# Bias as one row, leading products of ones, transposes one group ahead, four product buffers

### What does this kernel compute?

```python
def _L0_attn_ref(y_de, Wq, bq, Wk, bk, Wv, bv):
    c, t, e = y_de.shape                      # 16, 256, 128
    mask = jnp.tril(jnp.ones((t, e), dtype=y_de.dtype), k=-1)
    x = (y_de * mask).reshape(c, t, HEADS, PER_DIM)   # 16 heads of 8
    q = x @ Wq.T + bq
    k_ = x @ Wk.T + bk
    v = x @ Wv.T + bv
    scores = jnp.einsum('cthd,ctgd->cthg', q, k_) * (1.0 / e ** 0.5)
    attn = entmax15(scores, axis=-1)          # sort of 16, threshold, square
    out = jnp.einsum('cthg,ctgd->cthd', attn, v)
    return out.reshape(c, t, e)
...
x = _layernorm(x + _L0_attn_ref(x, ...), axis=-1)
x = _layernorm(x + _L0_ffn_ref(x, ...), axis=-1)      # 6 layers: windowed attention, FFN
x = _layernorm(x + _L1_attn_ref(x, ...), axis=-1)     # rotary attention
x = _layernorm(x + _L1_ffn_ref(x, ...), axis=-1)      # attention, experts
```

### What was edited?

The bias is fetched as one row of 384 instead of being spread over 128 partitions, and ahead of the weight. PE's program begins with 12 products of a 128x128 tile of ones with itself, whose results are overwritten; they wait only for the tile of ones. The transposed x goes to two PSUM banks in turn, and the transpose of the next group is issued ahead of the weight product of this one; ACT's copies follow the same order. The products of DVE use four buffers instead of three.

```diff
--- before.py
+++ after.py
@@ -148,16 +148,17 @@
     ORDER = EARLY + tuple(j for j in range(CH) if not j % HALVES)
     SCORE_FOLDS = {ORDER[0]: 0, ORDER[1]: 0, ORDER[2]: 1, ORDER[3]: 3}
     MIX_FOLDS = {ORDER[0]: 0, ORDER[1]: 0, ORDER[2]: 1, ORDER[3]: 2}
-    BUFFERS = 3
+    BUFFERS = 4
+    WARM = 12
     SCALE = 0.5 / float(E) ** 0.5
     QKV = 3 * E
     R = CH * H
     with Core(nc, "mix") as m:
         ident = first["ident"]
         own = lambda name, table, source, shape: Tables(m, name, a, {table: (source, shape, F32, False)})
-        weight, masking, biases = own("weight", "w", "mix_w", [QKV]), own("masking", "mask", "mix_mask", [E]), Tables(m, "biases", a, {"bias": ("mix_bias", [QKV], F32, True)})
+        weight, masking, biases = own("weight", "w", "mix_w", [QKV]), own("masking", "mask", "mix_mask", [E]), m.sb("bias", [QKV])
         counts = Tables(m, "counts", a, {"inv_count": ("inv_count", [G], F32, True), "neg_count": ("neg_count", [G], F32, True)})
-        w, mask, bias, invk, negk = weight["w"], masking["mask"], biases["bias"], counts["inv_count"], counts["neg_count"]
+        w, mask, bias, invk, negk = weight["w"], masking["mask"], biases, counts["inv_count"], counts["neg_count"]
         ones = m.sb("ones", [P])
         runs = m.sb("runs", [R, G])
         xm = m.sb("xm", [CH, E])
@@ -172,12 +173,12 @@
         mv = m.sb("mv", [CH, 2])
         veps = m.sb("veps", [CH])
         rstd = m.sb("rstd", [CH])
-        xT_ps = m.ps("xT_ps", [CH, P])
+        xT_ps = [m.ps(f"xT_ps{i}", [P]) for i in range(2)]
         qkv_ps = [m.ps(f"qkv_ps{j}", [512]) for j in range(CH)]
         S_ps = [bank[:, 0:G * H] for bank in qkv_ps]
         o_ps = [bank[:, 0:E] for bank in qkv_ps]
 
-        early_landed, late_landed = m.sem("early_landed"), m.sem("late_landed")
+        early_landed, late_landed, bias_landed = m.sem("early_landed"), m.sem("late_landed"), m.sem("bias_landed")
         ones_made, runs_made, half_made = m.sem("ones_made"), m.sem("runs_made"), m.sem("half_made")
         folds = sum(SCORE_FOLDS.values()) + sum(MIX_FOLDS.values())
         SORT, STEPS = 32, 10
@@ -219,11 +220,18 @@
         @block.scalar
         def _(act):
             first.fetch(act)
-            for table in (weight, biases, masking, counts):
+            act.dma_start(bias[0:1, :], a["mix_bias"].unsqueeze(0)).then_inc(bias_landed, 16)
+            for table in (weight, masking, counts):
                 table.fetch(act)
+
+            def keep_xT(n):
+                act.wait_ge(*xT_made(0, n + 1))
+                nc.scalar.copy(xT[:, ORDER[n], :], xT_ps[n % 2][:]).then_inc(xT_kept.sem, 1)
+
+            keep_xT(0)
             for n, j in enumerate(ORDER):
-                act.wait_ge(*xT_made(0, n + 1))
-                nc.scalar.copy(xT[:, j, :], xT_ps[:, j, :]).then_inc(xT_kept.sem, 1)
+                if n + 1 < CH:
+                    keep_xT(n + 1)
                 act.wait_ge(*qkv_made(0, n + 1))
                 nc.scalar.copy(qkv[:, j, :], qkv_ps[j][:, 0:QKV]).then_inc(qkv_kept.sem, 1)
             for n, j in enumerate(ORDER):
@@ -240,17 +248,26 @@
         @block.tensor
         def _(pe):
             mm = nc.tensor.matmul
-            biases.wait(pe)
             pe.wait_ge(ones_made, 1)
+            for n in range(WARM):
+                mm(qkv_ps[n % CH][:, 0:P], ones[:], ones[:], start=True, stop=True)
+            pe.wait_ge(bias_landed, 16)
             for j in ORDER:
                 mm(qkv_ps[j][:, 0:QKV], ones[0:1, :], bias[0:1, :], start=True, stop=False)
             first.wait(pe)
-            for n, j in enumerate(ORDER):
+
+            def flip_x(n):
+                j = ORDER[n]
                 if j in EARLY:
                     pe.wait_ge(early_landed, 16)
                 else:
                     pe.wait_ge(*masked(0, 1))
-                nc.tensor.transpose(xT_ps[:, j, :], X[:, j, :] if j in EARLY else xm[:, j, :], ident[:]).then_inc(xT_made.sem, 1)
+                nc.tensor.transpose(xT_ps[n % 2][:], X[:, j, :] if j in EARLY else xm[:, j, :], ident[:]).then_inc(xT_made.sem, 1)
+
+            flip_x(0)
+            for n, j in enumerate(ORDER):
+                if n + 1 < CH:
+                    flip_x(n + 1)
                 if n == 0:
                     weight.wait(pe)
                 pe.wait_ge(*xT_kept(0, n + 1))
```

### What did one profiled run look like?

The page is one execution under the profiler, slowest core; times in us unless marked ns, Lnnn a source line. Parts: engine busy times, 40 slices in busy tenths (PEclk is TensorE's granted clock), DMA queues, the critical chain, the costliest instruction groups (busy, mean ns, idle before and its releaser), DMA issues. The chain is left out here.

```text
span 789.3 us, 16995 instructions; the slowest of 8 cores (785.0 to 789.3 us)
## 1 busy us (share of the span) xinstructions
PE 638.3 (81%) x6061; PEld 409.8 (52%) x6096; DVE 608.1 (77%) x1302; ACT 488.5 (62%) x1045; POOL 442.8 (56%) x516
## 2 busy tenths in 40 slices
PE   5605569999999999999999999995356968796894
PEld 2405336665656566666656565653233535563563
DVE  2799489898998989898988998876678565653445
ACT  1120269797887879797979788773245736463220
POOL 4000598988879797979797887951263142500000
PEclk9956789999999999999999999999657989898798
DMA  5800001010500051032105010010050000000000
GB/s 127 233 15 1 0 2 49 1 48 7 180 26 26 24 163 48 2 102 85 49 1 167 20 50 24 25 32 18 10 169 1 2 0 2 1 1 2 0 1 13
DMA packets 34386, 34.10 MB, mean 43 GB/s; under 512 B 6528, under 2 KB 26752, under 8 KB 34304
## 3 DMA queue, kind: packets, MB, share of 16 engines
q1 hardware_dynamic: 33440, 32.49, 14.4%
q10 hardware_dynamic: 864, 0.54, 0.2%
HBM read 21.75 MB, written 0.26 MB: 28 GB/s over the span
## 5 line engine op out<-in xcount | busy, mean ns | idle before, releaser
L808 POOL TENSOR_TENSOR stack_t<-stack_qc,stack_sinq 128x256 f32<-128x256 f32 x192 | 147.0, 787 | 49.6 <-ACT stack_qc L846 49.6
L802 POOL TENSOR_TENSOR stack_rn<-stack_ss,all_neg_half 128x8 f32<-128x8 f32 x96 | 162.3, 1690 | 12.5 <-DVE stack_ss L1043 12.5
L915 PE MATMUL stack_q_ps<-early_wqk,stack_XT 128*128 128x512 f32 x192 | 106.1, 639 | 1.6 <-DVE stack_qk L1062 1.6
L861 ACT COPY early_QT<-stack_tr_ps 64x256 f32<-64x256 f32 x192 | 70.6, 367 | 44.4 <-PE stack_tr_ps L927 39.3
L1043 DVE TENSOR_REDUCE stack_ss<-stack_sq 128x8 f32<-128x512 f32 x96 | 65.0, 677 | 8.6 <-ACT stack_sq L842 8.6
L927 PEld LDWEIGHTS stack_tr_ps<-all_first_ident,stack_qk 128*128 128x128 f32 x384 | 44.9, 143 | 49.1 <-DVE stack_qk L1062 28.2
L842 ACT ACTIVATE stack_sq<-stack_q_ps 128x512 f32<-128x512 f32 x96 | 58.3, 607 | 18.7 <-PE stack_q_ps L915 18.7
L927 PE MATMUL stack_tr_ps<-all_first_ident,stack_qk 128*128 128x128 f32 x384 | 60.9, 282 | 9.9 <-DVE stack_qk L1062 8.3
L940 PE MATMUL stack_s_ps<-early_KT,early_QT 128*64 128x64 f32 x1536 | 55.3, 225 | 10.6 <-ACT early_KT L863 6.8
L813 POOL TENSOR_TENSOR stack_t<-stack_t 128x512 f32<-128x512 f32 x48 | 61.1, 1274 | 2.1 <-DVE stack_t L1051 0.3
L846 ACT COPY stack_qc<-stack_q_ps 128x512 f32<-128x512 f32 x96 | 57.1, 595 | 2.9 <-PE stack_q_ps L915 1.2
(11 more groups left out here) (327 smaller groups left out, 1562.5 us busy)
## 6 DMA issues: line engine op xcount, KB each, us to landing
stack_V<-stack_V SPq DMA_DIRECT2D x24, 384.0 KB, 3.4
early_wqk<-in_wqkv SPq DMA_DIRECT2D x12, 512.0 KB, 5.3
early_wv<-in_wqkv SPq DMA_DIRECT2D x6, 512.0 KB, 7.6
early_wo<-in_wo SPq DMA_DIRECT2D x6, 512.0 KB, 11.0
early_w<-in_w SPq DMA_DIRECT2D x6, 341.0 KB, 8.5
stack_V<-stack_V SPq DMA_DIRECT2D x24, 64.0 KB, 3.1
early_w<-in_w SPq DMA_DIRECT2D x6, 192.0 KB, 7.6
late_moe_w_g<-in_moe_w_g SPq DMA_DIRECT2D x1, 1024.0 KB, 8.1
```

What stands on the lines that cost most here:

```text
L802: pool.tensor_tensor(rn[:, n, :], ss[:, n, :], neg_half[:, 0:8], ALU.pow).then_inc(rn_made.sem, 1)
L808: last = pool.tensor_tensor(o, x, s, ALU.mult)
L861: copy(QT[rows, 2 * g:2 * g + 2, 4 * t:4 * t + 4, h, :], tr_ps[rows, 0:2, :].rearrange("p c (w x) -> p c w x", x=W))
L915: mm(bank(i, step, n)[:], hT(n % 2), wqk[:, p, n // 2].rearrange("p c n -> p (c n)"), start=True, stop=True) \
```

### How long did it take before?

| what | before |
|---|---|
| time, median of 3 runs | 789.53 us (789.46 to 796.5) |
| the profiled execution, its own time / span of its slowest core | 791.47 us / 789.3 us |
| spans of the 8 cores | 785.0 to 789.3 us |
| their mean granted PE clock | 0.918 to 0.926 |
| busy share PE / DVE / ACT / POOL | 81% / 77% / 62% / 56% |
| core 0, 10 to 20 us: busy PE / DVE / ACT | 8.51 / 4.06 / 1.56 us |
| core 0, 40 to 60 us: busy PE / DVE | 0.00 / 18.30 us, granted clock 0.50 |
| from issue to landing: ident / mix weight / bias (192 KB) | 2.7 / 2.9 / 5.6 us |

### What happened to the run time?

Faster: a run takes 1.0% less time than it did.

| | before | changed |
|---|---|---|
| first comparison, medians of 12 runs each | 795.61 us (789.46 to 865.87) | 787.43 us (784.29 to 853.11) |
| ratio, first comparison | | 0.9896, 95% interval 0.9863 to 0.9929 |
| second comparison, another time, one chip: medians of 16 and 12 runs | 789.76 us (788.6 to 865.04) | 786.36 us (783.21 to 802.25) |
| ratio, second comparison | | 0.9963, 95% interval 0.9939 to 0.9986 |
| profiled execution: time / span of the slowest core | 791.47 / 789.3 us | 787.12 / 783.8 us |

A forecast was written before the change was run, and what follows sets the result against it. The prediction took the mixer until the sort as one chain of PE and DVE; the sort comes 9 us sooner, or 6 us if the clock falls back, and about 7.7 us reach the end: 781.8 us, range 778.5 to 785.8 us.

The forecast's parts named there:

- the forecast 24 us: Mixer: the sort was to start at 24 us instead of 33.04 us, 9 us sooner.
- The mixer's opening is one chain to the sort, and what it loses arrives later.: Mixer until the sort at 33.04 us: one chain from PE's bias wait through DVE's products; later layers start earlier by what was won.
- The fourth buffer takes away DVE's wait of 3.37 us.: Mixer, DVE's products before the sort: a fourth buffer was to remove the 3.37 us DVE waits for a buffer.
- The products of ones decide, by raising PE's clock for the bias passes.: Mixer start: ones end near 5.7 us, PE's clock rises, eight bias passes take 2.7 instead of 5.48 us.
- its worse case: Mixer: PE's clock falls back during the one-row bias products, its sums run late, and 6 us are left.
- its better case: Mixer: with transposes and weight products faster too, DVE starts at about 11 us and the sort at 24, 9 us sooner.
- If the clock falls back, 6 us are left.: Mixer: should PE's clock fall during the one-row bias products, late sums leave a gain of 6 us.
- About 7.7 us reach the end, 781.8 us.: Layers behind the mixer: its gain reaches the kernel's end nearly whole, about 7.7 us, giving 781.8 us.
- its unlikely case: Long layers: slowest core's granted clock drops 0.02 of 0.92, costing about 10 us, ending at 792 us; slower by over 1%: 0.03.

### Why was the prediction wrong, and what in it was right?

The measured 787.43 us lies 1.6 us above the range of 778.5 to 785.8 us; the seven shortest of the twelve executions (784.29 to 787.69 us) have a median of 786.62 us, still above it. The step that failed is the last: that what the mixer wins would reach the end nearly whole, about 7.7 us. Side by side the median core won 7.9 us, but the slowest core, which sets the time, only 4.4 us, because some cores of the changed kernel lose 3.7 us, 6.5 us or more in a later layer. Inside the mixer two terms were wrong and made up for each other: the fourth buffer was given 3.37 us and gave nothing, and the order of the transposes was given nothing and gave 4.5 us. That the sort came out near the forecast 24 us is in that part luck.

The main cause of the measured gain is this: in the mixer's opening PE's sums of the scores ended last, not DVE's products, and two of the four edits moved them, until DVE's 12.7 us of unbroken work set the start of the sort. The one-row bias lets PE start its passes at 3.3 to 3.7 us instead of 6.6 to 8.7 us (alone: sort at 29.3 instead of 33.1 us, 784.99 us, 0.9945 of before). The transposes one group ahead take PE's idle gaps out of the weight products (together with the row, and nothing else: sort at 24.7 us, 784.45 us, 0.9923). The products of ones and the fourth buffer add nothing to the sort that can be seen (24.5 us with them). In time they may even cost something: the row and the new order took 783.02 us (0.9914) with the ones and three buffers, and 786.36 us (0.9963) with ones and four buffers, but in comparisons at different times, so this isn't settled. The new order without the bias row was not run.

- **The mixer's opening is one chain to the sort, and what it loses arrives later.** Right for the median core: the sort came 8.6 us sooner, the mixer's end 8.9 us, the median span 8.7 us in the profiled pair.
- **The fourth buffer takes away DVE's wait of 3.37 us.** This step failed too. The profile of the kernel before shows DVE waiting 3.37 us for a buffer at 27.53 us, but also PE summing until 32.6 us and the sort waiting for the last copy. A buffer would only have moved DVE's wait from one place to the other. With the bias row, the ones, four buffers and the old order of transposes the fourth product started at 19.92 us without a wait, and the sort then waited 4.59 us for PE's sums; it started no sooner than with the bias row alone (29.4 and 29.3 us). The fourth buffer alone, on the kernel before, was not run. With the whole change but three buffers there was no wait for a buffer at all, because the first sum was through at 18.4 us and the buffer was needed at 20.1 us. The wait was the shadow of PE's late sums.
- **The products of ones decide, by raising PE's clock for the bias passes.** Half right as a mechanism, wrong as a term. With them the eight one-row passes took 2.84 us instead of 5.48 us. But the ones fill PE until 5.2 to 6.4 us, depending on the core, while the row has landed at 3.1 to 4.1 us. Without them the slower passes start that much sooner, and the transposes begin at 9.50 instead of 9.12 us. What the clock gives, the ones have used up. Then, on most cores, the clock fell back, as the prediction had it for its worse case: the first weight product took 1.62 us for two passes, as long as before. On one core of the changed kernel, and one more with three buffers, it did not fall: that product took 0.88 us, DVE started at 10.2 and the sort at 22.9 us, as the prediction had hoped (11 and 24 us). So its better case exists, on 2 of the 32 profiled cores that ran the ones.
- **If the clock falls back, 6 us are left.** Missed in the good direction. The clock fell and the sort still came 8.3 us sooner on the slowest core, since the prediction gave the order of transposes no term of its own. Before, each group cost PE 2.39 us from product to product, with waits of 0.52 us for ACT's copy of the transposed x. With the next transpose in that gap the first products come 1.5 to 1.6 us apart, PE has next to no idle time, and its clock rises before or as the sums begin (granted 0.50 until 13 us and 0.97 from 13 to 14 us on the changed kernel's slowest core). The 40 passes of the sums then take 8.8 us instead of 10.4 us. They take 8.8 us without any product of ones too, and 10.7 us with the ones and the old order. On top of the bias row the order is worth 4.5 us of the sort's start (29.28 to 24.74 us), more than the row itself (3.8 us).
- **About 7.7 us reach the end, 781.8 us.** This is the step that put the time outside the range. The median core won 7.9 us, so the size holds there. The metric won less in the second comparison: the slowest core 4.4 us, the time 0.37%. On two cores compared, the loss arose at the start of the rotary attention, where the slower one was granted 0.79 and then 0.91 and the other 0.91 and then 1.00. The prediction had a loss by the clock only as its unlikely case. The first comparison can't be read against the forecast directly: in it the kernel before stood at 795.61 us; its ratio of 0.9896, applied to the 789.53 us that the prediction started from, would give 781.3 us, the other ratio, 0.9963, gives 786.6 us. So the saving was sized well for a median core and too large for the metric.

The Trainium skill, TensorE: Matmul & The Clock Gate, section What's actually happening, says that PE's clock is set by how busy PE has been recently. The weight products agree: with the ones and the old order PE was busy 6.43 of 8 us and stayed at 0.50, with the gaps filled it was granted 1.00 from 14 us on. The one-row bias passes don't fit that sentence taken alone: PE was busy throughout them until 9 us, and the clock was at 0.50 from 10 us on.

What stays open is why some cores lose time in the rotary attention: whether it comes from the earlier start as such or is made more frequent by the ones. Of the eight cores of each profiled execution, those that took 703.7 us or more from the mixer's end to the end, where the others took 700 to 702.5 us, were: three and three in the two of the changed kernel, three with the whole change but only three buffers, one with the whole change but the old order, one with the whole change without the ones, two with bias row and new order only, none with the bias row alone, and two in the kernel before.

### What carries over to other kernels?

Before a buffer is added for a wait, look at which engine ends last behind it: here DVE waited 3.4 us for a buffer, and PE, which held it, was also the one that the next stage waited for, so the buffer was worth nothing and PE's order 4.5 us. Here filling an engine's own gaps with its next independent instruction beat dummy work ahead of the program, which took as long as it gave on all but a few cores. Judge a shift in an early stage on the median core, and don't count on the slowest of eight to keep all of it: here it kept 4.4 of 7.9 us.

### What did the runs show of the hardware?

**The granted clock in the records is not to be trusted before its first change.** The windows of the kernel before, core 0, show 1.00 from the start to 34 us, but its passes of 384 columns took about 0.64 us each (two in 1.62 us, from start to modelled end) until the sums. In the changed kernel, core 2, two such passes took the same 1.62 us with a granted clock of 0.50 in their window, and four took 1.65 us at 0.97 to 1.00; on core 6, at 1.00, two took 0.88 us. So PE of the kernel before ran at the lower level, whatever its records say. It also follows that the mean granted clocks of the two kernels (medians of the dies 0.923 and 0.924 before, 0.920 and 0.914 after) can't be compared as they stand. The Trainium skill, TensorE: Matmul & The Clock Gate, section Seeing it yourself, warns that the clock events in a trace have been seen to be unreliable; the traces agree, with 1.62 us under both 1.00 and 0.50.

**One-row products mostly didn't hold the clock up.** In the changed kernel, core 2, the ones end at 6.3 us, the bias passes of one row by one row run back to back to 9.2 us, and the clock is at 0.50 from 10 us on, in windows of that core (columns: length; busy time and instructions of PE, PEld, DVE, ACT and POOL; granted clock, DMA share, GB/s):

```profile
6.00:8.00 2.00, 2.00 (x8) 1.21 (x7) 0.43 (x1) 0.00 (x0) 2.00 (x1) 1.00 0.04 6
8.00:9.00 1.00, 1.00 (x4) 0.37 (x2) 0.00 (x0) 0.00 (x0) 1.00 (x1) 1.00 0.00 0
9.00:10.00 1.00, 0.66 (x4) 0.34 (x3) 0.00 (x0) 0.43 (x2) 0.69 (x6) 0.82 0.17 39
10.00:11.00 1.00, 1.00 (x2) 0.59 (x3) 0.00 (x0) 0.00 (x0) 0.00 (x0) 0.50 0.92 152
```

PE was busy all the time until 9 us, and its clock fell all the same. So it did on 30 of the 32 profiled cores of the four runs with the ones. The other two are those whose bias passes began first, at 5.19 us, and whose transposes, products of all 128 rows, followed at 7.96 us; their clock stayed at 1.00. Starting early was not enough by itself: on a core of the run with three buffers whose passes began at 5.24 us the clock fell between 7 and 8 us. Without the ones the eight one-row passes ran 5.45 us back to back, and none of them became faster. That one row is the reason, and not another property of these passes, was not tested.
